# Vector work on weights, contents and aggregate reordered ahead of a gated graph layer's gates, and the gate products regrouped

### What is the reference?

```python
h = maximum(layernorm(x), 0)                          # x: (32, 256, 128)
xc = transpose(h)
c = relu(bn1(conv1d(xc, conv1_w)))                    # 1 tap
c = bn2(conv1d(c, conv2_w, pad=8))                    # 17 taps
x_conv = transpose(relu(c + xc))                      # "content"
s = h @ w_se.T + b_se                                 # 3 features
A = exp(-squared_distance(s, s)) * adj                # "affinity", "mask"
x_nmp = A @ relu(h @ w_msg.T + b_msg)                 # "aggregate"
gi = concatenate([x_conv, x_nmp], -1) @ w_ih.T + b_ih
gh = h @ w_hh.T + b_hh
r = sigmoid(gi_r + gh_r)                              # reset
z = sigmoid(gi_z + gh_z)                              # update
n = tanh(gi_n + r * gh_n)                             # candidate
out = x + (1 - z) * n + z * h
```

### What does the change do?

The low parts of the content and aggregate gate weights and both base sums are moved ahead of the four mask multiplies on the vector engine. The own and pair sums of both halves, then both content low parts, come ahead of both aggregate low parts; ScalarE makes both content high parts ahead of the aggregate's. TensorE takes the gate products gate by gate: both resets, both candidates, then the three pieces of the update gate. The set of instructions is the same.

```diff
--- before.py
+++ after.py
@@ -336,9 +336,9 @@
             for b in range(CORE_B):
                 affinity(b)
             content_hi(1)
+            content_hi(2)
             aggregate_hi(0)
             aggregate_hi(1)
-            content_hi(2)
             reset_tanh(0)
             reset_tanh(1)
             cand_tanh(0)
@@ -554,24 +554,23 @@
             dve.wait_ge(own_act, 1)
             dve.scalar_tensor_tensor(two(p_sum[:]), two(bank[B_PAIR[0]][:]), scale_c[:, 1:2], twice(p_own[:]),
                                      ALU.mult, ALU.add).then_inc(ps_done, 1)
+            dve.wait_ge(wg_hi_done, 2)
+            low(wg_lo[:, CON:AGG + 1], wg_raw[:, CON:AGG + 1], wg_hi[:, CON:AGG + 1]).then_inc(wg_lo_done, 1)
+            base_sum(1)
+            base_sum(2)
             dve.wait_ge(s_mask, 16)
             for b in range(CORE_B):
                 affinity(b)
-            base_sum(1)
-            own_sum(1)
-            pair_sum(1)
-            dve.wait_ge(wg_hi_done, 2)
-            low(wg_lo[:, CON:AGG + 1], wg_raw[:, CON:AGG + 1], wg_hi[:, CON:AGG + 1]).then_inc(wg_lo_done, 1)
-            content_lo(1)
-            aggregate_lo(0)
-            base_sum(2)
-            aggregate_lo(1)
-            own_sum(2)
-            pair_sum(2)
-            content_lo(2)
+            for c in (1, 2):
+                own_sum(c)
+                pair_sum(c)
+            for c in (1, 2):
+                content_lo(c)
+            for k in range(2):
+                aggregate_lo(k)
             residual(1)
+            residual(0)
             reset(0)
-            residual(0)
             reset(1)
             candidate(0)
             candidate(1)
@@ -753,17 +752,13 @@
             reset_part(1, HID, hid, first=True)
             pe.wait_ge(agl_done, 2)
             reset_part(0, AGG, agg, last_=True).then_inc(r_mm, 1)
-            update_part(0, HID, hid, first=True)
-            cand_part(0, AGG, agg, first=True)
             pe.wait_ge(xcl_done, 2)
             reset_part(1, CON, con)
             reset_part(1, AGG, agg, last_=True).then_inc(r_mm, 1)
-            cand_part(0, CON, con, last_=True).then_inc(in_mm, 1)
-            cand_part(1, CON, con, first=True)
-            cand_part(1, AGG, agg, last_=True).then_inc(in_mm, 1)
-            update_part(0, CON, con)
-            update_part(0, AGG, agg, last_=True).then_inc(z_mm, 1)
-            for q in (1, 2):
+            for c in range(2):
+                cand_part(c, CON, con, first=True)
+                cand_part(c, AGG, agg, last_=True).then_inc(in_mm, 1)
+            for q in range(len(PIECES)):
                 update_part(q, HID, hid, first=True)
                 update_part(q, CON, con)
                 update_part(q, AGG, agg, last_=True).then_inc(z_mm, 1)
```

### What does the profiler show before the change?

The page is one execution under the profiler, slowest core; times in us unless marked ns, Lnnn a source line. Parts: engine busy times, 40 slices in busy tenths (PEclk is TensorE's granted clock), DMA queues, the critical chain, the costliest instruction groups (busy, mean ns, idle before and its releaser), DMA issues.

```text
span 52.4 us, 777 instructions; the slowest of 8 cores (51.6 to 52.4 us)
## 1 busy us (share of the span) xinstructions
PE 45.3 (87%) x273; PEld 38.7 (74%) x273; DVE 40.4 (77%) x98; ACT 25.0 (48%) x44; POOL 4.7 (9%) x14
## 2 busy tenths in 40 slices
PE   2999935899999999999999999999999999997000
PEld 2999913584698888899987999988876687896000
DVE  3238199999999999999940799999694959889820
ACT  0360623536899994899102930081308040875100
POOL 4300708820000000000000000000000000000000
PEclk9999999999999999999999999999999999999999
DMA  0496899963999000000000000000000000000441
GB/s 0 150 243 41 252 286 292 286 246 87 394 407 328 28 0 0 0 0 0 0 0 0 0 0 0 13 0 0 0 0 0 0 0 0 0 0 0 167 174 59
DMA packets 1735, 4.52 MB, mean 86 GB/s; under 512 B 194, under 2 KB 1092, under 8 KB 1476
## 3 DMA queue, kind: packets, MB, share of 16 engines
q1 hardware_dynamic: 1440, 4.22, 25.9%
q10 hardware_dynamic: 292, 0.26, 1.5%
HBM read 3.96 MB, written 0.52 MB: 86 GB/s over the span
## 4 chain that ended last, share of the span: by engine, by line
PE 59%; DVE 15%; DMA 10%; ACT 5%; issue 5%; SPq 1%; DVEq 0%
PE bank L592 28%; PE bank L597 18%; DMA xt<-x_tok 10%; PE bank L626 4%; PE bank L616 3%; DVE cand L411 3%; PE bank L653 2%; DVE stats L354 2%; DVE xc L534 1%; DVE base L527 1%; ACT cand L278 1%; DVE xc_lo L540 1%; DVE tr L400 1%; PE bank L619 1%; ACT xc_hi L256 1%
## 5 line engine op out<-in xcount | busy, mean ns | idle before, releaser
L602 PE MATMUL bank<-ones 128*128 128x128 f32 x34 | 5.9, 353 | 1.0 <-DVE ones L419 1.0
L602 PEld LDWEIGHTS bank<-ones 128*128 128x128 f32 x34 | 5.7, 263 | 1.1 <-DVE ones L419 1.0
L388 DVE TENSOR_TENSOR mask<-bank,mask 128x512 f32<-128x512 f32 x4 | 2.5, 683 | 2.4 <-ACT bank L252 2.4
L354 DVE BATCH_NORM_STATS2 stats<-xt 128x6 f32<-128x128 f32 x8 | 1.7, 281 | 3.0 <-DMA xt<-x_tok 3.0
L592 PE MATMUL bank<-xa_hi,wa_hi 128*128 128x256 f32 x14 | 4.0, 285 | 0.0
L256 ACT ACTIVATE xc_hi<-xc 128x512 fp32r<-128x512 f32 x2 | 1.3, 631 | 5.7 <-DVE xc L534 5.7
L592 PE MATMUL bank<-xa_lo,wa_hi 128*128 128x256 f32 x14 | 4.0, 285 | 0.0
L592 PE MATMUL bank<-xa_hi,wa_lo 128*128 128x256 f32 x14 | 4.0, 284 | 0.0
L597 PE MATMUL bank<-dif,w_sum 128*128 128x256 f32 x16 | 3.8, 379 | 0.0
L252 ACT ACTIVATE bank<-bank 128x512 f32<-128x512 f32 x4 | 2.1, 589 | 3.4 <-PE bank L653 3.4
L597 PE MATMUL bank<-mask,msg 128*128 128x256 f32 x16 | 3.6, 379 | 0.0
(11 more groups left out here) (127 smaller groups left out, 120.6 us busy)
## 6 DMA issues: line engine op xcount, KB each, us to landing
w_raw<-w SPq DMA_DIRECT2D x1, 1088.0 KB, 9.2
mask<-mask_t SPq DMA_DIRECT2D x1, 1024.0 KB, 4.8
wg_raw<-wg SPq DMA_DIRECT2D x1, 576.0 KB, 10.4
res<-x_chan SPq DMA_DIRECT2D x1, 512.0 KB, 6.1
xt<-x_tok SPq DMA_DIRECT2D x2, 128.0 KB, 4.0
xt<-x_tok ACTq DMA_DIRECT2D x2, 128.0 KB, 4.2
out<-final SPq DMA_DIRECT2D x1, 256.0 KB, 2.1
out<-final SPq DMA_DIRECT2D x2, 128.0 KB, 2.0
```

What stands on the lines that cost most here:

```text
L354: last = dve.bn_stats(stats[:, t], xt[:, t])
L388: dve.tensor_tensor(mask[:, b], bank[B_DIST[b]][:], mask[:, b], ALU.mult).then_inc(aff_done, 1)
L602: pe.matmul(bank[B_WARM][:, 0:P], ones[:], ones[:], start=True, stop=True)
```

### What were the times without the change?

| | |
|---|---|
| median of 3 runs | 54.25 us (53.75 to 54.38) |
| the profiled execution: own time, span of its slowest core | 54.41 us, 52.4 us |
| spans of the eight cores | 51.6 to 52.4 us |
| granted TensorE clock, mean of each core | 0.977 to 1.000 |
| busy: TensorE matmul, weight load, vector, ScalarE | 45.3, 38.7, 40.4, 25.0 us |
| chain that ended last | TensorE 59%, vector 15%, DMA 10%, ScalarE 5% |

### Did it help?

| | before | after |
|---|---|---|
| median | 54.13 us (53.75 to 54.97, 18 runs) | 53.66 us (53.38 to 58.63, 18 runs) |
| spans of the eight cores in the profiled execution | 51.6 to 52.4 us | 50.6 to 51.7 us |
| first gate product to the last product of the first update piece | 9.43 us | 9.04 us |
| first gate product to the first update tanh | 9.88 to 9.90 us | 9.47 to 9.48 us |
| first gate product to the first tz, cand operation (L411) | 10.62 to 10.64 us | 10.19 to 10.20 us |

The account below looks back on a forecast made before the run. TensorE was taken to set the pace to the end of the matmuls, followed by a vector tail and store of unchanged length. Closing its hole gave 54.25 - 0.4 = 53.85 us, range 53.45 to 54.3.

Parts of the forecast that it names:

- TensorE sets the pace and has one hole of 0.38 us: TensorE, 25.9 us to matmul end: sets the pace; 0.38 us lost between gate products, awaiting second half's content low part.
- The weights' low parts and base sums fit into the 2.37 us ahead of the masks: Vector engine: 2.31 us of moved work fits into 2.37 us idle before mask multiplies, which still start at about 29.2.
- The aggregate does not come earlier, so only the hole closes: Second aggregate copy still begins at 36.59, low part ends at 37.9; gate products start at 36.2 as before.
- The update gates come last either way, and their first tanh starts directly behind its product: End of gate products: resets and candidates finish about 1.2 us earlier; first update tanh moves from 46.09 to about 45.7.
- The slower way: Aggregate, behind both content copies and low parts, slips past about 0.6 us slack; TensorE waits, giving about 54.6 us.

### Why was the prediction right on the time, and where its steps were short?

**The cause.** The kernel became 0.47 us faster (54.13 to 53.66, ratio 0.9913, interval 0.9896 to 0.9930) because TensorE no longer waits for the low part of the second half's content in the middle of the gate products. That wait stretched two steps between matmul starts from 0.23 us each to about 0.52 and 0.33, on all eight cores; in the changed kernel both are 0.23, and the way from the first gate product to the vector engine's first update operation fell from 10.63 to 10.20 us. The new vector and ScalarE order alone, with the old order of gate products, took 53.71 us and had that way at 10.24 to 10.25: it gives about 0.38 of the 0.43 us.

**"TensorE sets the pace and has one hole of 0.38 us": held for the hole.** The last product of the first update piece came 9.43 us behind the first gate product before, and 9.04 after. The work behind it kept its length: the vector tail ran 3.21 us before (46.82 to 50.03) and 3.21 after (45.76 to 48.97), and from there to the end of the span it was 2.37 and 2.33 us. TensorE did not set the pace quite to the end of the matmuls, as the step on the update gates shows.

**"The weights' low parts and base sums fit into the 2.37 us ahead of the masks": held.** They ran 26.09 to 28.24 on core 6, 0.31 us of idle time was left, and the masks did not move against the first gate product.

**"The aggregate does not come earlier, so only the hole closes": held, and it is also the reason for the hole.** The prediction laid the late content low part to its ScalarE copy just ahead of it. That is only the last link. Before the change the second half's own sum (L527) stood behind the second aggregate low part, which waits for a ScalarE copy and that for TensorE's last aggregate matmul:

```profile
37.22 0.69 DVE L545 TENSOR_TENSOR agg_lo<-bank,agg_hi 128x512 fp32r<-128x512 f32 x1 [0.44 <-ACT agg_hi L269]
37.82 0.74 DVE L527 SCALAR_TENSOR_TENSOR base<-bank,scale_c,base 128x512 f32<-128x512 f32 x1
```

With only the weights' low parts and base sums moved ahead, the kernel took 54.17 us (ratio 1.0019, 0.9991 to 1.0046): the vector engine then idled 0.92 and 1.04 us ahead of the aggregate low parts, and the content came as late as before. The content sums had to pass the aggregate. They can do so only since the other work is out of the way: with the new order but that work put back behind the masks, TensorE waited twice, 1.43 us together, and the kernel took 55.21 us. The content sums passed the aggregate on the vector engine and the content copies passed it on ScalarE in one edit; which of the two was needed stays open.

**"The update gates come last either way, and their first tanh starts directly behind its product": misread, with a small term left out.** Before, that tanh started directly behind the two candidate tanhs, without idle time on ScalarE, and the chain that ended last ran through the second candidate; after, ScalarE had been idle for 0.58 us when the product came. So the prediction gave the new gate order nothing, and it gives about 0.05 us: 10.24 to 10.25 us from the first gate product to the first update operation without it, 10.19 to 10.20 with it. The times can't show this (53.71 against 53.66), only the traces do. Against the first gate product the candidates' last products came 1.08 us earlier and the second reset's 1.78, where 1.2 was forecast for all; the first reset's did not move. Nearly all of that is off the path. Alone the new gate order is a loss: with the old vector order it took 55.47 us (a single run), because the hidden and aggregate products that stood ahead of the wait were no longer there to cover it, and TensorE's step there was 1.91 us. The Trainium skill, TensorE: Matmul & The Clock Gate, section "The mechanism", says that matmuls start and end strictly in program order; the trace agrees, since TensorE started none of the update gate's hidden products in those 1.91 us, though nothing they need was missing: the kernel before runs them ahead of the same wait.

**The size.** The forecast was 0.40 us off a starting time of 54.25. The starting time was 54.13 over more runs, which is 0.12 of the 0.19 us between forecast and result; the other 0.07 lies within the interval of the ratio (0.38 to 0.56 us). The eight cores' traces account for 0.42 to 0.44 us.

**The slower way did not happen.** It was that the aggregate's low parts, now behind both contents, slip past their slack. The second one started 1.02 us behind the first gate product before and after, since TensorE's release of its copy (0.74 us of waiting on ScalarE, 0.53 on the vector engine) and not the work ahead of it sets its start. It did happen with the weights' low parts and base sums put back behind the masks: TensorE then lost 0.54 us ahead of the aggregate's products.

### What carries over to other kernels?

When an operation comes late for another engine, look not only at how much work stands ahead of it in its own engine's order but at which operation ahead of it waits for something. Taking 2.3 us of other work out changed nothing here (54.17 us); passing the one that waits, once that work was out, closed the hole. An order of matmuls that looks scattered may be cover for a wait; regroup it only after the wait is gone (55.47 us without, 53.66 with). When cores start at different times, measure a stretch from an event inside it on every core: here the eight cores of an execution agreed to 0.03 us, where single runs scatter by some tenths.

### What did the hardware show beyond that?

In these traces a wait costs TensorE more than the long step at which it is seen. Behind every wait for a low part within the gate products the next step between matmul starts was also long, 0.30 to 0.35 us instead of 0.23 on all cores, so 0.07 to 0.12 us come on top. Written as what each of the two steps has over 0.23 us, it was 0.28 + 0.10 in the kernel before, 1.68 + 0.10 with the new gate order alone, 0.81 + 0.08 and 0.43 + 0.11 with the weights' low parts and base sums put back behind the masks. These sums match the change of the whole stretch to 0.05 us, which the first steps alone do not (they miss 0.10 to 0.17). Why the second step is long was not tried.
